# A two-layer Mamba and mixture kernel: first-layer state stacked on 128 partitions, the second layer's first products issued in the first layer's last steps, and D times x taken from the copied x

## What was changed

Three parts. (1) Layer one's state becomes 128 x 256, the heads' halves stacked, as in layer two: `recur` makes four products of 256 columns where it made two of 512, C is also written to partitions 64 to 127 (`second_c`), and the decays are copied per half (`exs`). (2) Step 0 of layer two: its loads, its five projections, convolutions and SiLUs and the first z and transposes are issued in the last two `step0` calls of layer one; the projections use banks 0 and 1 there. In all of layer one `h2T_low` now stands ahead of convolutions 3 and 4 (before, ahead of 4 alone). (3) In layer two, `XD` is made from `Xsb` in SBUF, and the bank of x is free again after the copy.

The diff, cut (moved functions are shown where they changed):

```diff
 # buffers
-        Ct = sb("Ct", [64, T])
+        CC = sb("Ct", [P, T])
+        Ct, C2 = CC[0:64, :], CC[64:P, :]
+        exs = sb("exs", [P, CH * 4])
-        S, S1 = SS[0:64, :], SS[:, 0:2 * P]
+        S1 = SS[:, 0:2 * P]
 # DMA queue of SyncE, end of layer one
             later_decays_of(STEPS - 1)
+            s0.zs.wait_ge(sp, STEPS - 1, CH)
+            nT_stored.wait_ge(sp, 0, 16)
+            load_hT(0)
+            xn_sig.wait_ge(sp, STEPS - 1, CH)
+            x1_stored.wait_ge(sp, 0, 16)
+            load_x1(0)
             store_back(STEPS - 2)
...
-            for i in range(2):
-                load_hT(i)
-                load_x1(i)
+            load_hT(1)
+            load_x1(1)
 # ScalarE
+            def second_c(L, s, i):
+                n, cp = L.state, L.cpart
+                s.t1.wait_ge(act, i, 0)
+                a.activation(C2[0:n, :], s.u_buf[cp:cp + n, 4, :], ACT.Silu).then_inc(s.c2.sem, 1)
             def raw1(i, j):
-                p = bank[2 + n % 2]
+                p = bank[(2 if i else 0) + n % 2]
             def chunk1(i, c):
                 a.activation(Xsb[:, q, :], p[:, :], ACT.Copy).then_inc(s1.xsb.sem, 1)
+                s1.xsb.wait_ge(act, i, c + 1)
                 for k in range(NH1):
-                    ins = a.activation(XD[:, q, P * k:P * (k + 1)], p[:, P * k:P * (k + 1)], ACT.Copy,
+                    ins = a.activation(XD[:, q, P * k:P * (k + 1)], Xsb[:, q, P * k:P * (k + 1)], ACT.Copy,
                                        scale=W[1]["D"][:, k:k + 1])
             def step0(f, b, n):
+                if f is None:
+                    raw1(0, 2)
+                    raw1(0, 3)
                 if b is not None:
                     h2T_copies()
+                if f is None:
+                    raw1(0, 4)
...
+                    second_c(L, s, f)
                     chunk(L, s, f, 0)
                 for c in range(CH):
                     if b is not None:
                         for j in LATE_UPS[c]:
                             up(b, j)
+                    if f is None:
+                        silu1(0, c)
+                        if c + 1 == CH:
+                            silu1(0, 4)
...
+                elif f is not None:
+                    raw1(0, 0)
+                else:
+                    chunk1(0, 0)
                 # nT copies of step b
...
+                elif f is not None:
+                    raw1(0, 1)
 # VectorE
-            def start(L, s, i):
+            def start(L, s, i, ch):
+                for half in range(2):
+                    rows = slice(64 * half, 64 * (half + 1))
+                    ch.put(v.tensor_copy(exs[rows, :].rearrange("p (c h) -> p c h", c=CH),
+                                         s.ex_buf[rows, 2, 0:n].rearrange("p (c h) -> p c h", c=CH)
+                                         [:, :, 4 * half:4 * half + 4]))
+                ch.see(dve)
-                v.tensor_scalar(S[:, :], S[:, :], flags[0:64, bass.ds(i, 1)], None,
-                                ALU.mult).then_inc(s.S.sem, 1)
+                v.tensor_scalar(S1, S1, flags[:, bass.ds(i, 1)], None, ALU.mult).then_inc(s.S.sem, 1)
             # sums
-                ch.put(v.tensor_tensor(s3, s3, ex3[0:n, 2, :].unsqueeze(2).to_broadcast([n, nh, hp]), ALU.mult))
+                ch.put(v.tensor_tensor(s3, s3, exs[:, 4 * c:4 * c + 4].unsqueeze(2).to_broadcast([P, nh // 2, hp]),
+                                       ALU.mult))
-                v.tensor_tensor(S[:, :], S[:, :], p[0:n, :], ALU.add).then_inc(s.S.sem, 1)
+                v.tensor_tensor(S1, S1, p[:, 0:2 * P], ALU.add).then_inc(s.S.sem, 1)
             # step0
-                    for j in range(4):
+                    for j in range(3):
                         conv(L, s, f, j, dve0)
                         keep_halo(L, s, f, j)
                 if b is not None:
                     h2T_low()
+                if f is None:
+                    for j in range(5):
+                        conv1(0, j)
                 if f is not None:
-                    conv(L, s, f, 4, dve0)
-                    keep_halo(L, s, f, 4)
+                    for j in range(3, 5):
+                        conv(L, s, f, j, dve0)
+                        keep_halo(L, s, f, j)
 # TensorE
             def recur(L, s, i, c):
-                filled(mm(p[:, :], s.Ct_buf[:, cols(c)], S[:, :]), s, L, f"inter{c}")
-                p = open_front(pe, L, s, i, f"state{c}")
+                mm(p[:, 0:2 * P], s.Ct_buf[:, cols(c)], S1[0:64, :]).then_inc(s.half.sem, 1)
+                r = open_front(pe, L, s, i, f"state{c}")
                 s.bs.wait_ge(pe, i, c + 1)
                 s.xs.wait_ge(pe, i, c + 1)
-                filled(mm(p[0:64, :], Bs[:, q, :], Xs[:, q, :]), s, L, f"state{c}")
+                mm(r[0:64, 0:2 * P], Bs[:, q, :], Xs[:, q, 0:2 * P])
+                filled(mm(r[64:P, 0:2 * P], Bs[:, q, :], Xs[:, q, 2 * P:4 * P]), s, L, f"state{c}")
+                s.half.wait_ge(pe, i, c + 1)
+                s.c2.wait_ge(pe, i, 1)
+                filled(mm(p[:, 2 * P:4 * P], C2[:, cols(c)], S1[64:P, :]), s, L, f"inter{c}")
             def step0(f, b, n):
+                if f is None:
+                    in_proj1(0, 2)
+                    in_proj1(0, 3)
                 if b is not None:
                     turned(b, "h2T", xo, h2_sig, CH)
+                if f is None:
+                    in_proj1(0, 4)
...
+                elif f is not None:
+                    in_proj1(0, 0)
+                else:
+                    z_xt1(0, 0)
                 # nT transposes of step b
...
+                elif f is not None:
+                    in_proj1(0, 1)
                 # rt products of step b
             # start of layer two
-            in_proj1(0, 0)
-            in_proj1(0, 1)
             s1.a.wait_ge(pe, 0, 1)
             # decay sums and their transpose
-            for j in range(2, 5):
-                in_proj1(0, j)
             chunk1(0, 0)
```

More of the change, by code:

```diff
@@ L58 @@
 EARLY_UPS, LATE_UPS = (0, 1, 2, 3), ((4,), (5,), (6,), (7,))
-DF0, DT0, DN, DB0 = 13, 15, 9, 11
+DF0, DT0, DN, DB0 = 15, 15, 9, 11
 class Signal:
@@ L411, in program @@
             s.y0 = sig(n + "y_sum_ready", CH)
+            s.half = sig(n + "inter_half", CH)
+            s.c2 = sig(n + "second_c_ready")
             s.yg = sig(n + "y_gated", CH)
@@ L438, in program @@
         s1.xd, s1.dg = counted(s0.xd, CH), sig(n + "dt_diagonals", CH)
+        s1.halos = sig(n + "halos_cleared")
         s1.half = sig(n + "inter_half", CH)
@@ L665, in store_back, with load_hT, load_x1 @@
                              SC[:, bass.ts(b, CH), :]).then_inc(sc_stored.sem, 16)
+            def load_hT(i):
+                front1(sp, "z", CH * (i - 1) - 1)
+                sp.dma_start((hT, h2T)[i % 2][:, :, :], xnT_d[i]).then_inc(s1.hT_loaded[i % 2].sem, 16)
+            def load_x1(i):
+                s1.x2.wait_ge(sp, i - 1, 0)
+                sp.dma_start((xin, xn)[i % 2][:, :, :], x1_d[T * i:T * (i + 1), :].rearrange("(c p) d -> p c d", p=P)
+                             ).then_inc(s1.x_loaded[i % 2].sem, 16)
             s0 = sets[0]
@@ L720, in _ @@
             sp.drain().then_inc(phase, 1)
-            def load_hT(i):
-                front1(sp, "z", CH * (i - 1) - 1)
-                sp.dma_start((hT, h2T)[i % 2][:, :, :], xnT_d[i]).then_inc(s1.hT_loaded[i % 2].sem, 16)
             def store_out(b, c):
@@ L730, in store_out @@
                              ).then_inc(out_stored[c].sem, 16)
[L732 to L736, removed]
             def load_decays(i, half):
@@ L1142, in up_weights_high, with raw1 @@
                                      scale=n2w[:, k:k + 1]).then_inc(up_high, 1)
+            def raw1(i, j):
+                blk, n = (j - 1) % 5, 5 * i + j
+                p = bank[(2 if i else 0) + n % 2]
+                act.wait_ge(s1.head_full[n % 2], n // 2 + 1)
+                if n == 0:
+                    s0.g_full.wait_ge(act, STEPS - 1, CH)
+                    s0.c2.wait_ge(act, STEPS - 1, 1)
+                    s0.halo.wait_ge(act, STEPS - 1, 5)
+                if j == 0:
+                    front1(act, "xt", CH * (i - 1) - 1)
+                    front1(act, "inter", CH * (i - 1) - 1)
+                    s1.g_full.wait_ge(act, i - 2, CH)
+                ub, w = UB[i % 2], W[1]["conv"]
+                a.activation(ub[:, blk, :], p[:, :], ACT.Identity, bias=w[:, blk, 4:5],
+                             scale=w[:, blk, 3:4]).then_inc(s1.xb.sem, 1)
+                s1.halo.wait_ge(act, i - 1, j + 1)
+                a.activation(xbuf[:, blk, 3:3 + T], p[:, :], ACT.Copy).then_inc(s1.xb.sem, 1)
@@ new lines, in silu1 @@
+            def silu1(i, j):
+                blk = (j - 1) % 5
+                ub, cb = UB[i % 2], CB[i % 2]
+                s1.u.wait_ge(act, i, j + 1)
+                if i == 0 and j == 0:
+                    s0.t1.wait_ge(act, STEPS - 1, CH)
+                if j == 0:
```

(158 more changed lines are left out.)

7 lines of the change are left out of this document (removed).

## The computation

```
xn = layernorm(x)
x  = x + mamba0_with_mlp(xn) + soft_tree(xn)          # layer one
xn = layernorm(x)
x  = x + mamba1(xn) + expert_choice_moe(xn)           # layer two

mamba(h):                       # inner width 512; heads x width: 8 x 64 (layer one), 4 x 128 (layer two)
  z, xBC, dt = split(h @ W_in)  # state size N: 16 (layer one), 64 (layer two)
  xBC = silu(causal_depthwise_conv(xBC) + b);  x, B, C = split(xBC)
  dt = softplus(dt + dt_bias);  A = -exp(A_log)
  state_t = state_(t-1) * exp(dt_t * A) + dt_t * x_t B_t^T
  y_t = state_t C_t + D * x_t
  return rmsnorm(y * silu(z)) @ W_out
expert_choice_moe: softmax scores, top 1024 tokens of each of 8 experts, gelu MLP, weighted scatter-add
```

## The kernel as it stood

| | us |
|---|---|
| median of 3 runs | 1532.46 (1532.32 to 1533.2) |
| profiled execution: its time, its span | 1534.23, 1532.4 |
| busy: TensorE (PE) | 1438.8 (94%) |
| busy: VectorE (DVE) | 1045.9 (68%) |
| busy: ScalarE (ACT) | 761.9 (50%) |
| busy: GpSimd (POOL) | 535.7 (35%) |
| chain that ended last | PE 63%, issue 16%, DVE 10%, POOL 8% |
| decays' load in layer two (m0big<-dA_d), issue to landing | 4.7 (median) |

### Its profile

One profiled execution on the slowest core, in us unless ns is written; L12 is line 12 of the kernel. 1 busy time (PEld: TensorE's weight loads), 2 busy tenths in 40 slices (PEclk: granted clock), 3 DMA queues, 4 the chain that ended last, 5 costly groups with the idle time before them and its releaser, 6 DMA issues.

```text
span 1532.4 us, 22928 instructions
## 1 busy us (share of the span) xinstructions
PE 1438.8 (94%) x7443; PEld 1063.4 (69%) x7443; DVE 1045.9 (68%) x2390; ACT 761.9 (50%) x1600; POOL 535.7 (35%) x631
## 2 busy tenths in 40 slices
PE   6899999999999999998698999999899999999996
PEld 4566767676766767677355555555578888888895
DVE  6978686867769686842687887878756465555542
ACT  4262533426262533522376676777656555555552
POOL 1344243342524234341123233332425343544343
PEclk9999999999999999998799998999999999999998
DMA  6120201203030201100411212211025333533322
GB/s 216 62 70 15 97 28 57 68 4 120 0 110 14 97 27 44 67 20 23 170 30 66 68 39 70 66 47 61 32 91 111 71 67 87 111 74 74 83 50 28
DMA packets 71847, 100.92 MB, mean 66 GB/s; under 512 B 13000, under 2 KB 58192, under 8 KB 71760
## 3 DMA queue, kind: packets, MB, share of 16 engines
q1 hardware_dynamic: 59472, 82.77, 16.6%
q0 software_dynamic: 12288, 17.05, 6.6%
HBM read 74.30 MB, written 25.49 MB: 65 GB/s over the span
## 4 chain that ended last, share of the span: by engine, by line
PE 63%; issue 16%; DVE 10%; POOL 8%; ACT 1%; DMA 1%; SPq 0%; DVEq 0%; POOLq 0%; ACTq 0%
PE bank L2160 59%; DVE u L1529 3%; POOL yb L960 2%; POOL Xs L952 2%; POOL ry L968 1%; PE bank L2269 1%; PE bank L2538 1%; DVE am L1973 1%; PE bank L2237 1%; POOL out L1018 1%; PE bank L2366 1%; POOL xg L991 1%; DVE xo L1690 1%; PE bank L2295 0%; DVE h2Tl L1697 0%
## 5 line engine op out<-in xcount | busy, mean ns | idle before, releaser
L2119 DVE TENSOR_TENSOR aml<-m0big,amh 128x512 fp32r<-128x512 f32 x128 | 88.0, 688 | 176.0 <-ACT amh L1385 175.9
L1018 POOL DMA_INDIRECT out<-EW,IDX x64 | 103.6, 1619 | 221.3 <-DVE EW L2114 206.7
L1380 ACT ACTIVATE m0big<-bank,eb 128x512 f32<-128x512 f32 x128 | 87.9, 687 | 162.8 <-PE bank L2160 147.2
L2160 PE MATMUL bank<-w2h,amh 128*128 128x256 f32 x512 | 147.9, 289 | 0.0
L2160 PE MATMUL bank<-w2h,aml 128*128 128x256 f32 x512 | 144.7, 283 | 0.0
L2160 PE MATMUL bank<-w2l,amh 128*128 128x256 f32 x512 | 144.6, 283 | 0.0
L1135 ACT ACTIVATE am<-bank,b 128x512 f32<-128x512 f32 x64 | 44.0, 687 | 151.8 <-PE bank L2160 151.2
L2160 PE MATMUL bank<-EW,am 128*128 128x256 f32 x512 | 115.8, 379 | 0.0
L2160 PEld LDWEIGHTS bank<-EW,am 128*128 128x128 f32 x512 | 97.2, 190 | 13.5 <-ACT am L1135 0.3
L2160 PEld LDWEIGHTS bank<-w2h,amh 128*128 128x128 f32 x512 | 97.6, 191 | 8.3 <-issue 5.8
L2160 PE MATMUL bank<-xTh,w1h 128*128 128x512 f32 x256 | 102.1, 399 | 0.6 <-DVE xTl L2036 0.6
(11 more groups left out here) (347 smaller groups left out, 3729.6 us busy)
## 6 DMA issues: line engine op xcount, KB each, us to landing
EW<-in_e_w SPq DMA_DIRECT2D x16, 1024.0 KB, 5.5
dA0b<-dA_d SPq DMA_DIRECT2D x16, 512.0 KB, 3.7
E<-dA_d SPq DMA_DIRECT2D x16, 512.0 KB, 5.5
m0big<-dA_d SPq DMA_DIRECT2D x16, 512.0 KB, 4.7
xin<-in_L_attn_x SPq DMA_DIRECT2D x8, 512.0 KB
xp<-in_L_attn_x SPq DMA_DIRECT2D x8, 512.0 KB, 3.8
rows_d<-xo SPq DMA_DIRECT2D x8, 512.0 KB, 3.0
x_d<-xb SPq DMA_DIRECT2D x8, 512.0 KB, 4.1
```

Source lines behind the costliest of these rows:

```text
L1018: g.indirect_dma_start(out=out_rows, out_offset=bass.IndirectOffsetOnAxis(ap=IDX[:, 4 * u + c:4 * u + c + 1], axis=0), in_=ye[:, q, c, :], ...
L1380: a.activation(am2[:, j % 2, :], bank[j % 2][:, :], ACT.Gelu, bias=eb1[:, u // 2, j:j + 1]).then_inc(gelu_sig.sem, 1)
L2119: v.tensor_tensor(aml[:, j % 4, :], am2[:, j % 2, :], amh[:, j % 4, :], ALU.subtract).then_inc(am_low.sem, 1)
L2160: return t.matmul(out_, lhsT, rhs, start=first, stop=last)
```

## Timing with the edit

New time over old: 0.9829, so faster.

The changed kernel takes 1507.99 us (median of four runs) against 1532.83 us of the kernel before. One of the four took 1611.48 us at a mean granted clock of 0.84 instead of 0.97 and is left out of comparisons; the other three took 1505.43 to 1508.90 us. Their ratio to the kernel before is 0.9829, 95% interval 0.9810 to 0.9849: 1.7% faster. Its profiled execution took 1507.09 us, with a span of 1505.1 us. TensorE is busy 1431.1 us (95%), VectorE 1035.0 (69%), ScalarE 773.8 (51%), GpSimd 531.4 (35%).

A forecast was written before the change was run, and what follows sets the result against it. TensorE, nearly always busy in layer one, was taken to bound most of each step there. The terms: 1532.5 - 9 (seam) + 2 (tail) - 7 (layer one) - 2 (D times x) = 1516.5, so 1516 us, between 1504 and 1528.

The forecast's parts named there:

- The first mask scan would wait only for its decays: Start of layer two: scan near 762 us at the latest instead of 771.27, about 9 us saved, perhaps 10.
- The tail loses 2 us: Between layer one's last two score rows: 11.7 us of added TensorE work, much of it in idle gaps; 2 us lost.
- Moving h2T's low parts ahead of a convolution: Layer one: removes most of TensorE's 7.4 us wait over five steps, some 8 us over seven.
- Stacking the state costs TensorE 0.1 us a chunk: Layer one: two more instructions a chunk, about 3 us in all; VectorE saves 0.8 us a chunk, mostly hidden.
- D times x from the copy saves layer two 2 us: Layer two: making D times x from the copy frees its bank earlier, 2 us off.
- The strongest way to slower: Split, reordered products cost TensorE 19 us over 32 chunks, tail loses 6: 1546 us; chance of slower 0.08.
- layer one's steps: Layer one: stacking the state and making h2T's low parts sooner together take 7 us off.
- the seam with the tail: From layer one's last steps to layer two's first mask scan: 9 us saved at the seam, 2 us lost in the tail.

The follow-up runs named there:

- the seam put back: Layer two's first loads, projections, convolutions, SiLUs, z and transposes returned behind the drain, against the changed kernel; 1526.21 us, ratio 0.9928 to the kernel before.

## Afterwards

### Why the prediction was right on the whole, and where it missed

The kernel went from 1532.8 to 1508.0 us; 1516 us was forecast, with 1504 to 1528 us. The gain has three main causes, and nearly all of it lies between the scores of layer one's first step and layer two's first mask scan: this stretch fell from 594.3 to 568.6 us, by 25.7 us. It grew again by 11.9 us with layer two's first products, convolutions and SiLUs put back behind the drain (kernel 1526.2 us), by 7.7 us with only the state unstacked (kernel 1519.7 us), and by 7.2 us with only the order undone in which VectorE makes the low parts of h2T for TensorE's products (kernel 1519.7 us). That is 26.8 us together. The kernel before took 1536.8 us on the chip of these three.

- *The first mask scan would wait only for its decays, 9 us saved.* The size is right: it is 10.3 us less from layer one's last scores to that scan, and the decays' load now leaves 5.2 us ahead of the scan instead of 14.1 us. That the scan waits for the load alone is not shown; VectorE's passes of the threshold search fill the time up to it.
- *The tail loses 2 us to 11.7 us of added TensorE work.* Wrong in sign: the stretch between the last two scores became 2.6 us shorter. Part of the added work stands ahead of it; with the seam put back, the last two stretches together took 128.7 us instead of 127.2, so over both the added work saved 1.5 us. It went into the gaps (3.89 us of idleness became 0.67 us), and the granted clock stayed at 2.4 GHz where it had been at 1.2 GHz from 688 to 703 us: 16 routing products took 1.85 us instead of 3.44 us. With the seam put back, the wait was 3.90 us again and the clock at 1.2 GHz. The forecast had named the clock and put no number on it.
- *Moving h2T's low parts ahead of a convolution removes most of a 7.4 us wait over five steps, some 8 us in all.* Right: 1.35 us in a middle step, and 7.2 us over all steps behind the first scores.
- *Stacking the state costs TensorE 0.1 us a chunk, 3 us in all, and its VectorE gain is mostly hidden.* The second part holds: VectorE's passes shrank by 0.36 us a chunk, not by the 0.8 us forecast, and none of it showed in the step. The first part is the step that failed, a price for which no row stood: TensorE gained 0.23 us a chunk, an estimate of 7 us in 32 chunks. Two products of 64 output partitions that follow each other run side by side: the pair takes 0.59 us, and one alone takes 0.58 us. The Trainium skill, page "TensorEngine Tiling (Array Packing)", section "Tiling Modes", says under its key properties that different tiles can load weights and multiply in parallel. The trace agrees, with 0.59 us for the pair. With an inter product put between the two, the same kernel took 1524.2 us and a step 86.30 us, 0.57 us a chunk more. The price that was forecast would have had the right sign for that order.
- *D times x from the copy saves layer two 2 us.* Not borne out: layer two took 3.4 us more between its first and last mask scan. With the bank held until D times x is done, as before the change, the copy as a source lengthened this stretch from 334.0 to 346.2 us (kernel 1515.9 instead of 1504.8 us, which is 0.9887 and 0.9806 of the kernel before on their chips). Four activations take 1.28 us from the copy and 1.14 us from the bank (1.11 us in the first chunk), and they start 0.63 us after the start of the copy instead of 0.47 us. The Trainium skill, page "VectorE: DVE Perf Modes", section "The TRN2 errata", gives ScalarE a fixed 224 cycles at 1.2 GHz for an SBUF source and 172 for PSUM, from which an estimate for four activations is 0.17 us. The trace agrees roughly, with a difference of 0.14 us, and 0.17 us in the first chunk. Free early, the bank gives back 7.7 of the 12 us, to 338.5 us: TensorE no longer waits for D times x. Its waits for the state grow from 8.0 to 14.1 us, and its mean granted clock over the stretch is 0.93, against 0.97 with the bank as the source. That the longer waits lower the clock is not shown: with the bank held it waited only 4.2 us for the state, at a clock of 0.94. How much of this part is lost for good stays open: five kernels with the copy and the early release took from 334.7 to 342.8 us between the two scans, two with the bank 334.0 and 335.1 us.
- *The strongest way to slower was a cost of 0.6 us a chunk for split and reordered products.* The split products in the order of the change gain; apart they cost 0.34 us a chunk against the unstacked state (2.40 against 2.06 us), so that way was open, at half the price.

Between the two spans lie 27.3 us: 25.7 us in the stretch above, 4.5 us ahead of it, 0.5 us behind the last mask scan, less the 3.4 us of layer two's mixer. Of the 4.5 us the stacked state is worth some 2 us as an estimate (8 chunks of 0.23 us); the rest was not traced to a part of the change. That 1508 us lies inside the range is in part luck: layer one's steps gave 8 us more than forecast and the seam with the tail 5 us more, and D times x, 5 us worse than forecast, took some of that back. With D times x from the bank the kernel took 1504.8 us, at the range's edge, on a chip where the kernel before took 1536.8 us.

### What to carry to other kernels

When a product fills only 64 output partitions, split its columns over the two halves and issue the two products one right after the other; here, with an inter product in between, the gain of 0.23 us a chunk turned into a loss of 0.34 us. Fill the TensorE gaps of a stage that ends at a drain with the next stage's first products: here they shortened that stage, as the clock stayed at 2.4 GHz. Before moving a ScalarE read from PSUM to a copy in SBUF to free a bank, price the longer read and look for the next wait behind the bank: here the early release gave back 7.7 of the 12 us that the copy as a source cost.

### What the runs showed of the hardware that was not expected

- Two float32 products of 64 output partitions and 256 columns, side by side: 0.59 us; one alone: 0.58 us; one of 512 columns: 1.00 us.
- Five projections, a gate product and four transposes, added to the last two steps of layer one, left these 1.5 us shorter: the granted clock stayed at 2.4 GHz where it had stood at 1.2 GHz for some 15 us.
- A wait that grew from 1.39 to 2.30 us in one piece was followed by the clock falling to 1.2 GHz for most of the next 9 us (0.50, then 0.72 of full speed), and the stretch between the two mask scans there took 9.22 us instead of 7.61 us. Why the longer of two such waits is followed by the fall in some chunks and not in others was not tried.
- VectorE's first pass over the state, half as many columns on twice the partitions, took 829 ns on average where it had taken 927 ns; single ones took 0.41 us and others 1.25 us. In the two steps read (437 to 565 us) the four long ones ran beside GpSimd's pass for D times x over 128 x 512, and the four short ones did not. No kernel was run without that overlap.
